# One contraction for distances, bias parts, nested slot tests, and the second layer's dense experts behind the last group

## The edit

Biases that were added by a one-row fp32 matmul are split into three bf16 parts on rows 0, 32 and 64, added by one bf16 matmul over 65 rows; the second layer's experts' output bias is added by VectorE, which now also empties their bank in ScalarE's place. Distances come from one contraction over 67 rows in place of two, with the squares inside it, so that the item `sqm` and its copy go and one exponential serves four tiles. Slot tests are nested: a failed test skips all later ones. `LAG` is 15 in place of 10. The first two groups' inputs and the weights up to `conv1` are loaded in `setup`; the edges are loaded after the other weights; the first waits are moved to where the values are used.

```diff
-    for a, z in list(zip(SLOT_CUTS, SLOT_CUTS[1:]))[PIECE_AT[piece]:PIECE_AT[piece + 1]]:
-        if a == 0:
-            fetch(a, z)
-        else:
+    def fetch_from(cuts):
+        if cuts:
+            a, z = cuts[0]
             with pool.If(n > a):
                 fetch(a, z)
+                fetch_from(cuts[1:])
+
+    cuts = list(zip(SLOT_CUTS, SLOT_CUTS[1:]))[PIECE_AT[piece]:PIECE_AT[piece + 1]]
+    if piece == 0:
+        fetch(*cuts.pop(0))
+    fetch_from(cuts)
...
-LAG = 10
+LAG = 15
...
-    "v1": [(PE, 0.9), (ACTE, 0.9)], "v2": [(PE, 3.6), (ACTE, 0.65)], "res": [(SP, 0.6)], "own": [(POOL, 5.3)]}
+    "v1": [(PE, 0.9), (ACTE, 0.9)], "v2": [(PE, 2.6), (DVE, 0.75)], "res": [(SP, 0.6)], "own": [(POOL, 5.3)]}
...
             def keys():
+                for to, dram in weights:
+                    sp.dma_start(to, dram).then_inc(weights_in, 16)
+                sp.wait_ge(bias_ready, 1)
                 sp.dma_start(KA[:, :].bitcast(I32), edge_index[0, :].rearrange("(p f) -> p f", p=P)).then_inc(keys_in, 16)
                 sp.dma_start(KB[:, :].bitcast(I32), edge_index[1, :].rearrange("(p f) -> p f", p=P)).then_inc(keys_in, 16)
-                for to, dram in weights:
-                    sp.dma_start(to, dram).then_inc(weights_in, 16)
...
                 if g == 0:
-                    pe.wait_ge(weights_in, 16 * len(weights))
+                    pe.wait_ge(first_weights_in, 16)
...
-                ten.did(mm(tiles_of(st.out[:, :]), env.ones[0:1, :], wide_row("l0_bias", D), False, True), "l0out", g)
+                if g == 0:
+                    pe.wait_ge(bias_ready, 1)
+                ten.did(mm(tiles_of(st.out[:, :]), env.bias_ones[:, :], wide_bias("l0_bias"), False, True), "l0out", g)
...
                 for part in range(2):
                     for j in range(GT):
-                        mm(Y[:, col(j)], HV[(2 * e + part) % 4][:, col(j)], env.w_f1("f1_w2", 2 * e + part), part == 0 and j == 0, False)
-                ten.did(mm(tiles_of(Y[:, :]), env.ones[0:1, :], env.f1_b2[0:1, e * D:(e + 1) * D].unsqueeze(1).to_broadcast([1, GT, D]), False, True), "v2", k)
+                        ins = mm(Y[:, col(j)], HV[(2 * e + part) % 4][:, col(j)], env.w_f1("f1_w2", 2 * e + part), part == 0 and j == 0, part == 1 and j == GT - 1)
+                ten.did(ins, "v2", k)
...
                 for j in range(GT):
-                    mm(st.out[:, col(j)], st.SE[:, col(j)], st.SE2[:, col(j)], j == 0, False)
-                    ins = mm(st.out[:, col(j)], env.neg_ones[:, :], st.SQ[:, col(j)], False, j == GT - 1)
+                    ins = mm(st.out[:, col(j)], st.PLACE[:, col(j)], st.OTHER[:, col(j)], j == 0, j == GT - 1)
                 ten.did(ins, "dist", g)
...
-            def keep_results(k):
-                if k >= 2:
-                    act.wait_ge(results_out[k % 2], 16 * (k // 2))
-                evacuate("v2", k, RES[k % 2][:, :], Y[:, :], ACT.Copy)
...
-                sca_link(go(st.SE[:, :], st.turned[0:3, :], ACT.Identity, bias=env.col("b_se")[0:3, :]))
-                go(st.SE2[:, :], st.SE[:, :], ACT.Copy, scale=2.0)
-                sca.did(go(st.SQ[:, :], st.SE[:, :], ACT.Square), "se", g)
+                one, two, three = slice(0, PLACE_STEP), slice(PLACE_STEP, 2 * PLACE_STEP), slice(2 * PLACE_STEP, PLACES_TO)
+                both, c = slice(0, 2 * PLACE_STEP), env.place_terms
+                go(st.PLACE[both, :], st.turned[both, :], ACT.Identity, bias=c[both, 0:1], scale=c[both, 1:2])
+                go(st.PLACE[three, :], st.turned[three, :], ACT.Square, bias=c[three, 2:3])
+                go(st.OTHER[one, :], st.turned[one, :], ACT.Identity, bias=c[one, 3:4], scale=2.0)
+                go(st.OTHER[two, :], st.turned[two, :], ACT.Square, bias=c[two, 2:3])
+                sca.did(go(st.OTHER[three, :], st.turned[three, :], ACT.Identity, bias=c[three, 0:1], scale=0.0), "se", g)
...
-                act.wait_ge(sca.done, sca.count("sqm", g))
                 after(ten, "dist", g)
-                for j in range(GT):
-                    ins = go(st.EX[:, j, :], st.out[:, j * P:(j + 1) * P], ACT.Exp, bias=st.nsq[:, j:j + 1])
-                sca.did(ins, "dist", g)
+                sca.did(go(flat(st.EX), st.out[:, :], ACT.Exp), "dist", g)
...
+            def keep_results(k):
+                e = k % EXPERTS1
+                if k >= 2:
+                    dve.wait_ge(results_out[k % 2], 16 * (k // 2))
+                after(ten, "v2", k)
+                did(v.tensor_tensor(tiles_of(RES[k % 2][:, :]), tiles_of(Y[:, :]), bcast(env.f1_b2[:, e * D:(e + 1) * D], [P, GT, D], 1), ALU.add), "v2", k)
...
                 if p.r is None:
-                    for j in range(SLOT_TILES):
-                        ins = mm(Y[p.m % 2][:, j * D:(j + 1) * D], env.ones[0:1, :], env.f2_b2s[:, :], False, j == SLOT_TILES - 1)
+                    ins = mm(Y[p.m % 2][:, 0:SLOT].rearrange("p (j n) -> p j n", n=D), env.bias_ones[:, :], wide_bias("f2_b2s", SLOT_TILES), False, True)
```

More of the change, by code:

```diff
@@ L598, in plan_a @@
                    "v1": CHUNKS1 * GROUPS, "v2": EXPERTS1 * GROUPS, "res": EXPERTS1 * GROUPS, "own": owns, "last": 1, "clear": 1, "begin": HALVES, "rows": AT_BATCHES * PIECES_OF_PAIR, "edge": AT_BATCHES, "fall": AT_BATCHES, "total": AT_BATCHES, "gates": 1, "xin": XINS})
-    rank = ["keys", "fill", "save", "lists", "last", "clear", "begin", "fall", "gates", "total", "edge", "rows", "xin", "ends", "sums", "count", "most", "encode", "index", "sort", "out", "hh", "xt3", "norm3", "stats3", "ot", "o", "nn", "t1", "gin", "r", "z", "xc", "nmp", "ghn", "cv", "att", "msg", "dist", "sqm", "se", "c1", "c2",
+    rank = ["keys", "fill", "save", "lists", "last", "clear", "begin", "fall", "gates", "total", "edge", "rows", "xin", "ends", "sums", "count", "most", "encode", "index", "sort", "out", "hh", "xt3", "norm3", "stats3", "ot", "o", "nn", "t1", "gin", "r", "z", "xc", "nmp", "ghn", "cv", "att", "msg", "dist", "se", "c1", "c2",
             "xt2", "norm2", "stats2", "gb", "gt", "comb", "weigh", "gate3", "gate2", "gate1", "y", "u2", "u1", "keep", "fetch", "res", "v2", "v1", "lg", "rh", "xt1", "norm1", "stats1", "l0out", "l0agg", "norm0", "stats0", "adjT", "load",
@@ L702, in phase_a @@
         link_sem, margins, weights_in = sem("vector_link"), sem("margins_cleared"), sem("weights_loaded")
-        x_in, adj_in, rows_out, x_out = ([sem(f"{n}_{s}") for s in range(STREAMS)] for n in ("x_loaded", "adj_loaded", "rows_stored", "x_stored"))
+        x_in, adj_in = env.x_in, env.adj_in
+        rows_out, x_out = ([sem(f"{n}_{s}") for s in range(STREAMS)] for n in ("rows_stored", "x_stored"))
+        bias_ready, first_weights_in = sem("bias_parts_ready"), env.first_weights_in
         results_out = [sem(f"results_stored_{k}") for k in range(2)]
@@ L718, in phase_a @@
         U1, U2, Y, S = B[1], B[2], B[3], B[7]
-        streams = [StreamA(sb, s, env) for s in range(STREAMS)]
+        streams = env.streams
         H1, H2 = ([sb(f"{n}_{k}", [P, GT * P]) for k in range(2)] for n in ("h1", "h2"))
@@ L800, in _ @@
             for what, k in order:
-                if what == "load":
+                if what == "load" and k < STREAMS:
+                    continue
+                elif what == "load":
                     load(k)
@@ L830, in _ @@
             g_ = nc.gpsimd
+            for st in streams:
+                g_.memset(st.H1P[:, :, :], 0.0).then_inc(margins, 1)
             g_.iota(env.node_id[:, :], pattern=[[P, NT1]], base=0, channel_multiplier=1).then_inc(iota_done, 1)
@@ L997, in conv_1 @@
                 after(sca, "weigh", N0 * g + N0 - 1)
+                if g == 0:
+                    pe.wait_ge(weights_in, 16 * len(weights))
                 ten.did(mm(st.out[:, :], env.w("conv1"), flat(st.XT), True, True), "c1", g)
@@ L1365, in _ @@
[L1365 to L1372, removed]
@@ L1373, in _, with prepare @@
-            for b in range(6, 0, -1):
-                ins = v.tensor_tensor(env.sign[:, b:b + 1], env.sign[:, b:b + 1], env.sign[:, b - 1:b], ALU.mult)
-                link(ins)
-            v.memset(env.tail_i[:, 0:SLOTS], (NODES << SRC_BITS) | KEY_BASE)
-            v.memset(env.tail_i[:, SLOTS:2 * SLOTS], 0)
+            def prepare():
+                parts, rest = [env.bias_temp(k) for k in range(3)], env.bias_rest
+                v.memset(env.bias_ones[:, :], 1.0)
+                link(v.memset(env.bias_parts[:, :], 0.0))
+                for k, part in enumerate(parts):
+                    link(v.tensor_copy(part, rest))
+                    if k < 2:
+                        link(v.tensor_tensor(rest, rest, part, ALU.subtract))
+                for k, part in enumerate(parts):
+                    at = slice(k * BIAS_STEP, k * BIAS_STEP + 1)
+                    ins = v.tensor_copy(env.bias_parts[at, :], part[at, :])
+                ins.then_inc(bias_ready, 1)
+                dve.wait_ge(iota_done, 4)
+                link(v.tensor_copy(env.tile_id[:, :], env.tile_id_i[:, :]))
```

(70 more changed lines are left out.)

85 lines of the change are left out of this document (32 added, 53 removed).

## The computation

```python
# layer 0, graph part
out = einsum('bnm,bme->bne', adj, x @ W) + bias;  x = x + where(out >= 0, out, prelu_a * out)
# layer 0, experts: router (softmax, two best of 6), each expert x -> relu -> relu -> linear
# layer 1, graph part ("first layer" chain goes on in the same group)
h = relu(bn1(conv1d(x, conv1_w)));  x_conv = relu(bn2(conv1d(h, conv2_w, 17 taps)) + x)
s = x @ w_se.T + b_se;  sq = sum(s * s, -1)
dist = sq[:, :, None] + sq[:, None, :] - 2 * einsum('bnd,bmd->bnm', s, s)
x_nmp = (exp(-dist) * mask) @ relu(x @ w_msg.T + b_msg)
x = x + gru(concat([x_conv, x_nmp]), x)
# layer 1, experts: gates from attention over edges, then 4 experts, all dense
agg = segment_softmax_sum(h[src], dst);  w = softmax(top_2(layernorm(agg)))
for e in range(4): out += g[e] * (gelu(x @ W1[e] + b1[e]) @ W2[e] + b2[e])
# layers 2 and 3 follow: adjacency with W_rel, W_root, shared and routed experts; masked attention, experts
```

## The kernel as it stood

| | before |
|---|---|
| median of 3 runs | 3707.05 us (3705.76 to 3719.5) |
| profiled execution, its own time | 3729.23 us |
| its span | 3727.5 us |
| mean granted TensorE clock | 0.814 |
| PE busy | 2629.2 us (71%) |
| DVE busy | 1930.6 us (52%) |
| ACT busy | 1292.4 us (35%) |
| POOL busy | 1331.1 us (36%) |
| chain that ended last | PE 20%, issue 9%, DVE 6%, unknown queue 5%, ACT 4%, POOL 2% |

### One profiled run, no edit

The page is one execution under the profiler, slowest core; times in us unless marked ns, Lnnn a source line. Parts: engine busy times, 40 slices in busy tenths (PEclk is TensorE's granted clock), DMA queues, the critical chain, the costliest instruction groups (busy, mean ns, idle before and its releaser), DMA issues. The chain is left out here.

```text
span 3727.5 us, 42615 instructions
## 1 busy us (share of the span) xinstructions
PE 2629.2 (71%) x12712; PEld 1877.1 (50%) x12712; DVE 1930.6 (52%) x4958; ACT 1292.4 (35%) x2878; POOL 1331.1 (36%) x1227
## 2 busy tenths in 40 slices
PE   5677887887978999877103317587878787687871
PEld 2344454444544555544103316476767677676761
DVE  5888776677746221123346664476564144645012
ACT  3233444444453554333001102232344343343430
POOL 0011100000164000244664566414423655564565
PEclk8777788897989999987556657798988888798985
DMA  2000000000213010211002114253435655565762
GB/s 104 4 24 15 12 13 12 12 12 12 51 44 81 18 32 23 65 48 43 14 11 73 39 38 111 62 136 94 123 87 146 158 147 153 125 177 128 193 176 66
DMA packets 306500, 268.84 MB, mean 72 GB/s; under 512 B 92679, under 2 KB 237045, under 8 KB 305734
## 3 DMA queue, kind: packets, MB, share of 16 engines
q1 hardware_dynamic: 271462, 219.87, 20.7%
q0 software_dynamic: 34784, 46.03, 6.5%
HBM read 203.31 MB, written 63.70 MB: 72 GB/s over the span
## 5 line engine op out<-in xcount | busy, mean ns | idle before, releaser
L854 POOL TENSOR_TENSOR a_rstd<-a_var,minus_half 128x4 f32<-128x4 f32 x64 | 108.2, 1691 | 1241.8 <-DVE a_var L1408 1233.2
L1501 DVE TENSOR_TENSOR room<-room 128x1024 f32<-128x1024 f32 (+1 forms) x356 | 487.9, 1391 | 56.8 <-ACT room L1264 47.8
L2011 POOL DMA_INDIRECT c_slots<-sent,c_tokens_of_slots x340 | 351.5, 1034 | 441.2 <-PE bank L2180 320.8
L2061 PE MATMUL bank<-c_slots_t,c_expert_w 128*128 128x256 f32 x1360 | 370.0, 418 | 65.5 <-ACT weights_f L2252 44.1
L2252 ACT ACTIVATE weights_f<-bank,c_expert_b 128x256 f32<-128x256 f32 x680 | 278.4, 473 | 327.8 <-PE bank L2061 237.0
L2061 PE MATMUL bank<-c_expert_w,weights_f 128*128 128x128 f32 x2720 | 362.3, 291 | 23.2 <-DVE c_made L2432 11.0
L2061 PEld LDWEIGHTS bank<-c_expert_w,weights_f 128*128 128x128 f32 x2720 | 355.7, 207 | 34.2 <-issue 21.1
L2061 PEld LDWEIGHTS bank<-c_slots_t,c_expert_w 128*128 128x128 f32 x1360 | 271.0, 210 | 115.5 <-issue 65.3
L2432 DVE TENSOR_TENSOR c_made<-bank,c_expert_b 128x256 f32<-128x256 f32 x170 | 72.1, 424 | 427.3 <-PE bank L2061 216.4
L886 PE MATMUL bank<-a_h1p,weights_a 128*128 128x512 f32 x544 | 268.0, 645 | 11.0 <-ACT a_dist_exp L1232 7.0
L79 POOL DMA_INDIRECT room<-table_dram,own_rows x178 | 181.9, 1022 | 169.9 <-issue 169.9
(11 more groups left out here) (485 smaller groups left out, 5010.6 us busy)
## 6 DMA issues: line engine op xcount, KB each, us to landing
c_expert_w<-in_weights_c SPq DMA_DIRECT2D x340, 256.0 KB
made<-c_made SPq DMA_DIRECT2D x170, 128.0 KB
results_dram<-a_results SPq DMA_DIRECT2D x64, 256.0 KB
room<-results_dram SPq DMA_DIRECT2D x16, 1024.0 KB
c_expert_b<-in_f_b SPq DMA_DIRECT2D x170, 64.0 KB
room<-in_adj SPq DMA_DIRECT2D x32, 256.0 KB
sent<-c_rows_to_send SPq DMA_DIRECT2D x32, 256.0 KB
c_slots<-sent,c_tokens_of_slots POOLq DMA_INDIRECT x340
```

The lines of the kernel that those rows point to most:

```text
L854: rstd.did(g_.tensor_tensor(st.rstd[:, :], st.var[:, :], env.minus_half[:, 0:GT], ALU.pow), what, k)
L1501: v.tensor_tensor((dv[:, :, 0, :], other(dv))[j], sv[:, :, 0, :], other(sv), (ALU.min, ALU.max)[j]).then_inc(sort_step, 1)
L2011: pool.indirect_dma_start(out=XS[p.r % S_BUFS][:, j, :], out_offset=None, in_=env.sent_dram[p.q], in_offset=bass.IndirectOffsetOnAxis(ap=T ...
L2061: return nc.tensor.matmul(out, lhsT=lhsT, rhs=rhs, start=start, stop=stop, skip_group_check=True)
```

## Expected

It took TensorE and VectorE to bound the first three quarters of the first 1965 us, then GpSimd's gathers. 90 + 40 + 70 + 35 - 30 = 205 us gave 3500 us, range 3415 to 3610.

## On the chip

Change in run time: -3.5%.

| | before | after |
|---|---|---|
| median of ten runs each | 3710.01 us (3704.56 to 3727.54) | 3585.84 us (3560.85 to 3604.14) |
| ratio, 95% interval | 1 | 0.9647 (0.9614 to 0.9681) |
| profiled execution / its span | 3729.23 / 3727.5 us | 3568.35 / 3566.6 us |
| mean granted TensorE clock | 0.814 | 0.827 |
| scale (`a_rstd`) of the last group | 1540.58 us | 1397.66 us |

The profiled pair lies 160.9 us apart and the medians 124.2 us, since the profiled execution of before is one of its longer runs and that of after one of its shorter; what follows weighs by ratios of timed runs and uses the traces to see where the time went. By the traces 114.2 of the 160.9 us come from the first phase and 46.7 from the second.

A forecast was written before the change was run, and what follows sets the result against it.

The forecast's parts named there:

- narrow bias matmuls: Groups of four tiles, first phase: these matmuls go from TensorE; counted within a joint 40 us, no size of their own.
- an earlier start: Start of the kernel: the first matmuls no longer wait for all weights; counted within a joint 40 us.
- half of the distance matmuls: Groups of four tiles, first phase: half of these TensorE matmuls go; counted within a joint 40 us.
- one round trip: Groups of four tiles, first phase: one trip through ScalarE goes; counted within a joint 40 us.
- The largest term: First phase's TensorE-bound stretch: at lag 15 nearly all of about 110 us of dense-expert matmuls leave it; 90 us counted.
- the forecast 1410 us: End of the last group, whose scale came at 1540.58 us before, expected near 1410.
- The 30 us given back: Behind the last group: fifteen groups of dense experts follow and can slow the edges through ScalarE's order; 30 us taken back.
- The 105 us for nested slot tests: GpSimd's gathers: long pauses read as failed slot tests, which nesting cuts; 70 us there, 35 in the second half.
- the 40 us: First phase: earlier first matmuls, narrow bias matmuls, half the distance matmuls and one ScalarE round trip together; 40 us gained.

## Looking back

### Why the prediction was right in its direction, and wrong in most of its sizes

The time fell by 3.5%, from 3710 to 3586 us. The forecast was 3500 us with 3415 to 3610: the side and the range held, the likeliest case was 86 us too low. Behind it most terms were off, some up and some down, and that the range held is in part luck: a gain that was hardly counted made up for much of one that never came.

**The main cause** is one that the forecast had only as a small part of other terms: one-row fp32 bias matmuls left TensorE, and with one of them the emptying of a bank left ScalarE. The bias of the second layer's experts went to VectorE, which also took the emptying of their bank; with that alone put back the ratio rose from 0.9647 (0.9614 to 0.9681) to 0.9822 (0.9775 to 0.9869), and the first phase ended at 1910.0 us in place of 1850.8. Four other bias adds became bf16 parts; with these alone put back the ratio was 0.9814 (0.9761 to 0.9868), the first phase ended 31.8 us later and the second was 16.3 us longer. The rows of the kernel before had the price: 76.4 us for the experts' bias, 48.3 us for 64 instructions of one row by 512 columns, 57.4 us for those of 128 columns in the second phase. The forecast gave "narrow bias matmuls", together with an earlier start, half of the distance matmuls and one round trip, 40 us, and didn't name the experts' bias or the second phase's biases as terms. A matmul with one row looks like nothing and was costed so. The experts' half is not the matmuls alone: of the 37.8 us by which it put the last group back, 13.4 us were bias matmuls and 20.2 us dense experts that the planner, the part of the program that fixes each engine's order, set ahead of the last group's end when it had the old entry for this item. Bias, bank and order were not tried apart.

**The largest term, 90 us for taking the dense experts out of the stretch that TensorE bounds, was wrong as a net gain.** It counted the experts' busy time there as time gained, nearly one for one. With the lag (the number of groups that the dense experts run behind) back at 10, TensorE spends 110.2 us on dense experts ahead of the last group's scale (GpSimd's last layer-norm step of the groups, after which the gathers follow) in place of 29.6, and the scale comes 43 us later: of 80.7 us of work taken away, about half was worth its time. And the kernel with lag 10 is faster: 0.9514 (0.9488 to 0.9540). So the lag of 15 costs 1.33% of the old time, some 49 us, part of which may lie in the second phase. That the last group's scale came near the forecast 1410 us (1397.66) is luck: of the 142.9 us from 1540.58, putting back the lag, the four bias adds and the experts' bias, each alone, took 43, 37 and 38 us, and the earlier start is some 13.

**The 30 us given back were too few, and this is the step where the sum broke.** That more experts would slow the edges was seen; its size was guessed from ScalarE's order. With the dense experts of all groups but the first left out, the last group's scale stayed at 1396.23, but GpSimd's power, which follows the first half's last edge sums, came at 1672.9 us in place of 1811.2: the experts behind the last group hold up the edges by 138 us. From the last group's scale to that power are 277 us without experts, 331 with a lag of 10, 414 with 15. So the five groups more cost 82 us there, where the forecast took back 30, and gave 43 ahead of it. In the kernel before it was 380 us. Part of the change works against this: with the experts' bias on TensorE and the emptying of their bank on ScalarE again, the last group came 38 us later and the end of the phase 59, so some 21 us arose behind the last group, where VectorE then waited 210.3 us for ScalarE's exponentials between 1300 and 1990.

**The 105 us for nested slot tests (70 in the first half's gathers, 35 in the second's) did not come.** With flat tests the span of the trace differs by 1.2 us, and the first phase ends at the same 1850.8; the timed ratios, 0.9704 (0.9673 to 0.9736) against 0.9647, overlap at their ends. The step that failed was reading "issue", a wait for which the profile shows no releaser, as time spent in tests. It was a wait for a free room of those that the gathered rows land in: long pauses ended 1.0 us after VectorE's last sum of a batch, before the change too (seven of eight over 3 us; one such sum ended at 1689.38, and the next gather came at 1690.39). The rows for that were in the trace of before; VectorE's rows around the ends of the pauses would have taken 105 us out of the sum.

**Distances in one contraction** were part of the 40 us and brought nothing: with two contractions the ratio is 0.9642 (0.9603 to 0.9681), though TensorE is 65 us busier. In the first 1395 us of the changed kernel TensorE is busy for 1035, so work taken from it need not shorten them; why it did in the bias adds and not here isn't settled. The one contraction puts more wide activations on ScalarE ahead of the same matmuls.

**The earlier start** shows in the traces: the second scale of group 0 comes at 30.74 us in place of 43.82. It was not run alone.

What stays open: the second phase took 46.7 us less in the profiled pair, of which the bias adds may explain 16.3; runs in which its code was the same varied from 1690 to 1717 us, so neither that nor the rest is settled by the traces. With the lag at 10 the gain is 4.9%; beyond the two bias parts, which were measured at a lag of 15, about 1.4% are left, and how much of that is the earlier start was not measured.

### What to carry to other kernels

Cost a bias row on TensorE by its columns and its type, never by its one row, and look for an engine that has to empty the bank anyway and can add the bias then. Where a planner orders the work, a change of engine or price also changes the order: compare the order before giving the gain to the work. Before moving work "off the bottleneck", find what the place it goes to waits for: here it landed beside a stage that shares two of its engines, and five groups more gave back 82 us there for 43 freed. A pause that the profile puts down to nothing can be a wait all the same: line its ends up with the last instructions of the other engines.

### What the runs showed of the hardware

While gathers follow each other on GpSimd at 1.3 us, ScalarE and VectorE can stand for tens of microseconds on work that TensorE has finished. VectorE, ScalarE and TensorE in order of time, in the changed kernel:

```profile
1722.17 0.69 DVE L1479 TENSOR_TENSOR a_results<-bank,f_b 128x512 f32<-128x512 f32 x1 [38.07 <-remote]
```

```profile
1683.51 0.69 ACT L1219 ACTIVATE a_h<-bank,cols 128x512 f32<-128x512 f32 x1 [1.46 <-remote]
1727.67 0.69 ACT L1219 ACTIVATE a_h<-bank,cols 128x512 f32<-128x512 f32 x1 [43.48 <-remote]
```

```profile
1682.10 3.57 PE L900 MATMUL bank<-weights_f,a_h 128*128 128x128 f32 x16 [6.94 <-ACT a_h L1219]
1685.50 1.88 PE L900 MATMUL bank<-spare_tiles,weights_f 128*128 128x512 f32 x4
```

The matmuls that both wait for had ended by 1687.4. ScalarE's item waits for TensorE's counter alone, VectorE's for that and for an earlier store. VectorE went on at 1722.17 and ScalarE at 1727.67, with TensorE idle for 41 us meanwhile. With one more instruction of about 1 us behind each gather no such wait was left: 0 against 286.8 us of the two engines. The first phase's gathers of keys run at the same 1.3 us and show waits of this kind of 9.5 us at most, so the pace is not all that it takes. What holds the two engines was not found: it isn't shown that TensorE's counter was late, and a delay in the waiting engines themselves was not ruled out. The Trainium skill, page "SBUF — State Buffer", section "Who interferes with whom", says that a DMA never contends with a compute engine; it speaks of memory ports, and these waits, which no run here ties to a port, neither confirm nor refute it.
